# Full attention with projections from split operands, layer norm sequence by sequence, and a bank of its own for the sums

## What was changed

The query, key and value weights and the normalised, turned input are split into high and low fp32r parts, and each projection is three products of those. Layer norm is done for one sequence in the run-in; the others are normalised and turned inside the rounds, in the second round of the sequence before. Four of the eight v projections of the first sequence move into round 0. The sums get a PSUM bank of their own, pv keeps one bank of its two, and two of the four reciprocals of a round move behind a projection in VectorE's order. In the run-in, the maxima of round 0 alternate between two pairs of banks. Buffers are reused for the added probabilities.

```diff
 def full_plan(pairs):
 
-    plan = [("proj", g, k) for g in range(2) for k in range(2)]
-    plan += [("max", 0, j) for j in range(TPC)] + [("maxT", 0)] + [("v", 0, u) for u in range(2 * TPC)]
+    plan = [("stats", 0), ("scaled", 0), ("ln", 0), ("proj", 0, 0), ("proj", 0, 1), ("max", 0, 0), ("max", 0, 1)]
+    plan += [("proj", 1, 0), ("max", 0, 2), ("proj", 1, 1), ("max", 0, 3), ("v", 0, 0), ("v", 0, 1), ("maxT", 0)]
+    plan += [("v", 0, 2), ("v", 0, 3)]
     total = B * pairs
     for g in range(total + 1):
         c, n = divmod(g, pairs)
         now, nxt, nxt2, prev = g < total, g + 1 < total, g + 2 < total, g > 0
         v = [("v", c + 1, 2 * (n - 2) + i) for i in range(2)] if now and c + 1 < B and 2 <= n < 6 else []
+        first = [("v", 0, u) for u in range(4, 2 * TPC)] if g == 0 else []
+        stats = [("stats", c + 1)] if now and c + 1 < B and n == 0 else []
+        scaled = [("scaled", c + 1)] if now and c + 1 < B and n == 1 else []
+        ln = [("ln", c + 1)] if now and c + 1 < B and n == 1 else []
         o = [("out", c - 1, i) for i in range(TPC)] if now and c and n == 1 else []
         r = [("recip", g - 1, j) for j in range(TPC)] if prev else []
-        plan += [("sc", g, 0)] * now + [("max", g + 1, 0)] * nxt + [("pv", g - 1, 0)] * prev
+        plan += [("sc", g, 0)] * now + stats + [("max", g + 1, 0)] * nxt + [("pv", g - 1, 0)] * prev + first[0:2]
         plan += v[0:1] + o[0:2] + [("max", g + 1, 1)] * nxt
-        plan += [("sc", g, 1)] * now + [("pv", g - 1, 1)] * prev + [("max", g + 1, 2)] * nxt
+        plan += [("sc", g, 1)] * now + first[2:4] + [("pv", g - 1, 1)] * prev + [("max", g + 1, 2)] * nxt + scaled
         plan += v[1:2] + o[2:4] + [("sum", g - 1)] * prev + r[0:2]
-        plan += [("sc", g, 2)] * now + [("max", g + 1, 3)] * nxt + [("pv", g - 1, 2)] * prev + r[2:4]
-        plan += [("proj", g + 2, 0)] * nxt2
-        plan += [("sc", g, 3)] * now + [("maxT", g + 1)] * nxt + [("proj", g + 2, 1)] * nxt2
+        plan += [("sc", g, 2)] * now + [("max", g + 1, 3)] * nxt + [("pv", g - 1, 2)] * prev
+        plan += [("proj", g + 2, 0)] * nxt2 + r[2:4]
+        plan += [("sc", g, 3)] * now + [("maxT", g + 1)] * nxt + [("proj", g + 2, 1)] * nxt2 + ln
         plan += [("pv", g - 1, 3)] * prev + [("norm", g - 1)] * prev
...
         bank = lambda m, n=1: ctx.enter_context(nc.psum_tensor(f"{tag}_{m}", [P, n, S], F32))
         pj = [bank(f"odd_jobs{i}")[:, 0, :] for i in range(2)]
         p1, p2 = bank("for_max", 2), bank("scores", 2)
-        po = [bank(f"pv{i}")[:, 0, :] for i in range(2)]
-        ln = LayerNorm(sh, ctx, tag, [p2[:, i, :] for i in range(2)])
+        both = bank("pv_and_sums", 2)
+        po, ps_sum = both[:, 0, :], both[:, 1, :]
+        ln = LayerNorm(sh, ctx, tag)
+        w_hi, w_lo = ({m: sb(f"{m}_{part}", [P, heads * dh], F32R) for m in WEIGHTS} for part in ("hi", "lo"))
+        x_hi, x_lo = (sb(f"xnT_{m}", [P, 2, S], F32R) for m in ("hi", "lo"))
...
-        added = sb("probs_added", [P, 2, 2, S])
-        acc = sb("probs_sum", [P, 2, 2, S])
+        added = [w[m].rearrange("p (x n) -> p x n", x=2) for m in ("wq", "wk")]
+        acc = sh.xnT[:, :].rearrange("p (g x n) -> p g x n", g=2, x=2)
...
+            if what == "ln":
+                return s_xlo, item[1] + 1
...
+        def max_bank(g, j):
+            return both if g == 0 and j % 2 else p1
+
+        def split_product(out, stationary, moving):
+            for part, (a, b) in enumerate(((0, 0), (1, 0), (0, 1))):
+                last = nc.tensor.matmul(out, stationary[a], moving[b], start=(part == 0), stop=(part == 2))
+            return last
...
+            def low_weights(k):
+                m, half = chunks[k]
+                at = slice(half * S, (half + 1) * S)
+                pool.wait_ge(s_whi, k + 1)
+                nc.gpsimd.tensor_tensor(w_lo[m][:, at], w[m][:, at], w_hi[m][:, at].bitcast(F32),
+                                        ALU.subtract).then_inc(s_wlo, 1)
+
+            pool.wait_ge(sh.wsem[stage], 16)
+            nc.gpsimd.memset(negmax[:, :, :, :], 0.0).then_inc(s_const, 1)
+            ln.rstd_of(pool, 0)
+            low_weights(0)
+            low_weights(1)
...
+            for k in range(2, len(chunks)):
+                low_weights(k)
+            pool.wait_ge(s_wlo, len(chunks))
...
+                if n == 0 and c + 1 < B:
+                    ln.rstd_of(pool, c + 1)
+                if n == PAIRS // 2:
+                    add_bias(c)
...
+                if what == "ln":
+                    ln.turned(pe, item[1], odd_bank(item))
...
+                    m, at = WEIGHTS[k], slice(n * P, (n + 1) * P)
+                    pe.wait_ge(s_wlo, split_at[m, n * P // S])
+                    pe.wait_ge(s_xlo, c + 1)
+                    split_product(ps, (w_hi[m][:, at], w_lo[m][:, at]),
+                                  (x_hi[:, c % 2, :], x_lo[:, c % 2, :])).then_inc(s_proj, 1)
...
+                    pe.wait_ge(s_wlo, split_at["wv", half])
+                    pe.wait_ge(s_xlo, c + 1)
+                    rows, at = slice(i * P, (i + 1) * P), slice(half * S, (half + 1) * S)
+                    split_product(ps, (x_hi[:, c % 2, rows], x_lo[:, c % 2, rows]),
+                                  (w_hi["wv"][:, at], w_lo["wv"][:, at])).then_inc(s_v, 1)
...
-                    if j == 0 and g >= 2:
-                        pe.wait_ge(s_norm, g - 1)
+                    if j == 0 and g:
+                        pe.wait_ge(s_norm, g)
+                    if j == 0 and not g:
+                        pe.wait_ge(s_neg, TPC)
                     for x in range(2):
-                        last = nc.tensor.matmul(po[g % 2][x * dh:(x + 1) * dh, :],
+                        last = nc.tensor.matmul(po[x * dh:(x + 1) * dh, :],
...
                     g = item[1]
-                    ps = odd_bank(item)
                     pe.wait_ge(s_acc, g + 1)
+                    if g:
+                        pe.wait_ge(s_rec, TPC * g)
+                    if not g:
+                        pe.wait_ge(s_neg, TPC)
                     for x in range(2):
-                        last = nc.tensor.matmul(ps[x * dh:(x + 1) * dh, :], ones[:, :], acc[:, g % 2, x, :],
+                        last = nc.tensor.matmul(ps_sum[x * dh:(x + 1) * dh, :], ones[:, :], acc[:, g % 2, x, :],
...
+            for m, half in chunks:
+                at = slice(half * S, (half + 1) * S)
+                nc.scalar.copy(w_hi[m][:, at], w[m][:, at]).then_inc(s_whi, 1)
             for item in plan:
                 what = item[0]
-                if what == "proj":
+                if what == "ln":
+                    c = item[1]
+                    act.wait_ge(ln.s_T, c + 1)
+                    nc.scalar.copy(x_hi[:, c % 2, :], pj[fills[item] % 2]).then_inc(s_xhi, 1)
...
-            dve.wait_ge(s_bvo, 1)
-            nc.vector.tensor_tensor(bo[:, :], po[0][:, 0:D], w["bo"], ALU.add).then_inc(s_bo, 1)
-            dve.wait_ge(s_const, 5)
             for item in plan:
                 what = item[0]
-                if what == "proj":
+                if what == "stats":
+                    ln.stats_of(dve, item[1])
+                elif what == "ln":
+                    c = item[1]
+                    dve.wait_ge(s_xhi, c + 1)
+                    nc.vector.tensor_tensor(x_lo[:, c % 2, :], pj[fills[item] % 2], x_hi[:, c % 2, :].bitcast(F32),
+                                            ALU.subtract).then_inc(s_xlo, 1)
+                elif what == "scaled":
+                    ln.scaled(dve, item[1])
...
-                    nc.vector.reciprocal(recip[:, at], pj[fills["sum", g] % 2][:, at]).then_inc(s_rec, 1)
+                    nc.vector.reciprocal(recip[:, at], ps_sum[:, at]).then_inc(s_rec, 1)
```

More of the change, by code:

```diff
@@ L216, in rstd_of, with turned, copied @@
                                 ALU.pow).then_inc(self.s_rstd, 1)
-    def turned(self, pe, c):
-        if c >= 2:
-            pe.wait_ge(self.ready, c - 1)
+    def turned(self, pe, c, ps=None):
+        if ps is None:
+            ps = self.ps[c % 2]
+            if c >= 2:
+                pe.wait_ge(self.ready, c - 1)
         for i in range(TPC):
             pe.wait_ge(self.s_xn, c * TPC + i + 1)
-            last = self.sh.nc.tensor.transpose(self.ps[c % 2][:, i * P:(i + 1) * P], self.xn_tile(c, i),
+            last = self.sh.nc.tensor.transpose(ps[:, i * P:(i + 1) * P], self.xn_tile(c, i),
                                                self.sh.ident[:, :])
         last.then_inc(self.s_T, 1)
-    def copied(self, act, c):
+    def copied(self, act, c, ps=None):
         nc = self.sh.nc
         act.wait_ge(self.s_T, c + 1)
-        dst, ps = self.sh.xnT[:, c * S:(c + 1) * S], self.ps[c % 2][:, :]
+        dst, ps = self.sh.xnT[:, c * S:(c + 1) * S], self.ps[c % 2][:, :] if ps is None else ps
         if self.split:
@@ L2136, in full_attention @@
     SLOTS = 3
+    WEIGHTS = ("wq", "wk", "wv")
     with ExitStack() as ctx:
@@ L2157, in full_attention @@
```

(82 more changed lines are left out.)

## What the kernel has to compute

```python
x = x + _L3_attn_ref(_layernorm(x, axis=-1), L3_attn_Wq, ..., L3_attn_bo)

def _L3_attn_ref(x, Wq, bq, Wk, bk, Wv, bv, Wo, bo):
    EMB, H, DH = 128, 16, 64
    B, S, E = x.shape

    def proj(W, b):
        return (jnp.einsum('bse,de->bsd', x, W) + b).reshape(B, S, H, DH).transpose(0, 2, 1, 3)
    q, k, v = proj(Wq, bq), proj(Wk, bk), proj(Wv, bv)
    scores = jnp.einsum('bhsd,bhtd->bhst', q / jnp.sqrt(jnp.float32(DH)), k)
    attn = jax.nn.softmax(scores, axis=-1)
    out = jnp.einsum('bhst,bhtd->bhsd', attn, v)
    out = out.transpose(0, 2, 1, 3).reshape(B, S, H * DH)
    return jnp.einsum('bsd,ed->bse', out, Wo) + bo
```

## Baseline

| what | before |
|---|---|
| time, median of 3 runs | 1937.91 us (1936.89 to 1940.28) |
| the profiled execution: time, span | 1941.68 us, 1939.9 us |
| TensorE busy | 1581.1 us (82%) |
| VectorE busy | 1151.8 us (59%) |
| ScalarE busy | 806.6 us (42%) |
| GpSimd busy | 788.7 us (41%) |
| full attention: reduction to maxima, x128 | 1211 ns each on VectorE |
| reciprocals, x128 | 921 ns each on VectorE |
| additions of probabilities, x64 | 2366 ns each on GpSimd |
| exponentials, x128 | 1023 ns each on ScalarE |

### Its profile

The page is one execution under the profiler, slowest core; times in us unless marked ns, Lnnn a source line. Parts: engine busy times, 40 slices in busy tenths (PEclk is TensorE's granted clock), DMA queues, the critical chain, the costliest instruction groups (busy, mean ns, idle before and its releaser), DMA issues. The chain is left out here.

```text
span 1939.9 us, 25105 instructions
## 1 busy us (share of the span) xinstructions
PE 1581.1 (82%) x9222; PEld 911.5 (47%) x9222; DVE 1151.8 (59%) x2847; ACT 806.6 (42%) x1175; POOL 788.7 (41%) x832
## 2 busy tenths in 40 slices
PE   3677578799987999299997799799999999995084
PEld 2455456544445777144444577533443433433053
DVE  6665697578856765668872423356667667664102
ACT  4562334146654544336653433254344344340041
POOL 5441444322226655512223523244444445453623
PEclk8787699569987999559988899899999999996597
DMA  2000000100000000200000100000000000005123
GB/s 73 1 2 1 29 0 1 74 1 1 2 1 21 1 1 1 123 1 1 2 1 1 46 1 0 1 0 1 1 1 1 1 1 1 1 1 185 42 65 90
DMA packets 20825, 37.57 MB, mean 19 GB/s; under 512 B 1760, under 2 KB 18144, under 8 KB 19552
## 3 DMA queue, kind: packets, MB, share of 16 engines
q1 hardware_dynamic: 18656, 31.76, 4.7%
q0 software_dynamic: 2048, 4.21, 0.7%
HBM read 26.50 MB, written 9.47 MB: 19 GB/s over the span
## 5 line engine op out<-in xcount | busy, mean ns | idle before, releaser
L1857 DVE CUSTOM_DVE_ANT_0 s_masked_scores<-s_for_max,s_mask_qk 128x128 bf16<-128x128 f32 (+3 forms) x512 | 227.7, 488 | 64.7 <-PE s_for_max L1693 61.0
L2211 POOL TENSOR_TENSOR s_probs_added<-s_probs 128x1024 f32<-128x1024 f32 x64 | 151.4, 2366 | 273.2 <-ACT s_probs L2347 273.2
L1649 POOL TENSOR_SCALAR_AFFINE_SELECT s_probs<-s_probs 128x256 f32<-128x256 f32 x256 | 100.9, 406 | 315.7 <-ACT s_probs L1794 250.6
L2347 ACT ACTIVATE s_probs<-s_scores 128x1024 f32<-128x1024 f32 x128 | 131.0, 1023 | 197.1 <-PE s_scores L2285 197.0
L2371 DVE TENSOR_REDUCE s_negmax<-s_for_max 128x2 f32<-128x1024 f32 x128 | 155.1, 1211 | 83.9 <-PE s_for_max L2259 83.4
L1138 POOL TENSOR_TENSOR s_hidden_lo<-s_hidden,s_hidden_hi 128x512 fp32r<-128x512 f32 x108 | 142.5, 1320 | 119.4 <-ACT s_hidden_hi L1249 119.4
L1693 PE MATMUL s_for_max<-s_k_stack,s_q_stack 32*128 32x128 f32 (+3 forms) x512 | 138.3, 444 | 32.7 <-DVE s_max_wide L1857 26.2
L1693 PEld LDWEIGHTS s_for_max<-s_k_stack,s_q_stack 32*128 32x128 f32 x512 | 69.2, 206 | 170.4 <-DVE s_max_wide L1857 113.9
L2296 PE MATMUL s_pv<-s_probs,s_v 128*64 128x512 f32 x512 | 139.1, 624 | 0.0
L1794 ACT ACTIVATE s_probs<-s_scores 128x1024 f32<-128x1024 f32 x128 | 126.9, 1022 | 23.9 <-PE s_scores L1714 20.3
L2378 DVE RECIPROCAL s_recip<-s_odd_jobs 128x128 f32<-128x128 f32 x128 | 112.3, 921 | 23.6 <-PE s_odd_jobs L2306 23.6
(11 more groups left out here) (424 smaller groups left out, 3629.8 us busy)
## 6 DMA issues: line engine op xcount, KB each, us to landing
s_w<-extra SPq DMA_DIRECT2D x2, 2048.0 KB, 10.0
wbuf<-w SPq DMA_DIRECT2D x1, 3460.0 KB, 10.8
s_probs<-extra SPq DMA_DIRECT2D x1, 2898.0 KB, 9.7
wbuf<-w SPq DMA_DIRECT2D x1, 2888.0 KB, 14.6
wbuf<-w SPq DMA_DIRECT2D x1, 2124.0 KB, 7.9
dispatched<-s_empty_slots SPq DMA_DIRECT2D x1, 2064.0 KB, 15.9
s_rows<-dispatched SPq DMA_DIRECT2D x8, 258.0 KB
expert_rows<-s_empty_slots SPq DMA_DIRECT2D x1, 2048.0 KB, 21.5
```

Of the source, the lines that this page charges most:

```text
L1649: last = nc.gpsimd.affine_select(out=diag, in_=diag, compare_op=ALU.is_ge, fill=0.0, base=0, pattern=[[0, diag.shape[1]], [1, P]], channel ...
L1857: last = nc.vector.tensor_tensor_reduce(out=junk[:, m % 2, at:at + n], in0=p1[m % 2][:, at:at + n], in1=mask[:, S - n:S], scale=1.0, scala ...
L2211: nc.gpsimd.tensor_tensor(added[:, half, :, :], probs[:, g % 2, 2 * half, :, :], probs[:, g % 2, 2 * half + 1, :, :], ALU.add).then_inc(s_ ...
L2347: nc.scalar.activation(probs[:, g % 2, j, :, :], p2[:, :, :], ACT.Exp, scale=dh ** -0.5).then_inc(s_exp, 1)
```

## Timing with the edit

New time over old: 0.985, so faster.

| what | before | after |
|---|---|---|
| time, median | 1939.1 us (1936.89 to 1941.56, 4 runs) | 1909.51 us (1908.18 to 1911.17, 4 runs) |
| span of the profiled execution | 1939.9 us | 1909.4 us |
| TensorE busy | 1581.1 us | 1561.3 us |
| VectorE busy | 1151.8 us | 1162.6 us |

The ratio is 0.985, with a 95% interval of 0.9832 to 0.9867: 29.6 us less by the medians. The forecast was 1905 us, with a range of 1886 to 1921 us.

The account below looks back on a forecast made before the run. The prediction took TensorE to bound the rounds of full attention. Its terms, 22 + 9 - 3 + 15 - 9 - 3 = 31 us saved, led to a likeliest 1905 us, range 1886 to 1921 us.

Parts of the forecast that it names:

- inside the rounds TensorE is the bound, so work taken from it counts: Full attention rounds: TensorE busy 222.90 of 228.00 us at clock 1.00, so work taken from it comes off the end.
- three split products save 0.37 us of a projection, 31 us in all: Projections in rounds: 1.06 us becomes about 0.69; about 22 us from projecting twice in 30 rounds, 9 from 24 v projections.
- the sums' bank and the single pv bank are even, 3 us off: Rounds: removing 0.18 us idle before turned maxima offsets about 0.3 us of pv waiting for normalisation; 3 us taken off.
- the first scores 15 us earlier, for one sequence normalised instead of four, four v products fewer and two pairs of banks for the maxima: Run-in, before the first round: these three changes together should bring the first scores some 15 us earlier.
- the give-back: Rounds: normalising three sequences there costs about 3 us each, 9 in the sum, and four v products in the first round 3.

## Afterwards

### Why the prediction was right, and where its sum was not

The time fell by 29.6 us, to 1909.51 us; 1905 us was forecast from a sum of 31 us (taken off the 1937.91 us known then, that is 1906.9 us). The direction held, and so did the reason that TensorE is the bound in the rounds. That the total came so near is in good part luck: the terms were off on both sides, and the errors evened out.

The largest single part of the gain is not the cheaper products that the change is named for, but a move in VectorE's order: two of the four reciprocals of a round now stand behind the low part of the first projection, so that the bank of the second projection is released earlier. With that one move undone and everything else kept, a plain round (one without v products, outputs or layer norm) grew from 13.37 to 13.84 us and the time from 1909.51 to 1924.69 us (by the ratios to before, 0.0071, 13.8 us); with the sums' own bank undone as well it was 1926.41 us, 15.3 us. Next come the order of the run-in (undone: 1919.1 us, 9.1 us by the ratios) and the split products (undone: 1918.5 us, 7.6 us net). These three kernels ran on the same chip, and the runs of the first (1923.8 to 1925.3 us) lie above all runs of the other two (1917.5 to 1921.2 us), which can't be told apart.

The order and the split need each other. A plain round took 14.00 us before, 13.84 with the split alone, 13.69 with bank and order alone and 13.37 with both. In the rounds, undoing either costs about the same, 13.9 us for the order (3.1 of them in one round, the second) and 13.1 for the split; the split is worth less in the time because the first scores come 5.4 us earlier without it. Alone, bank and order brought 0.9963 of the time of before, 7 us, and the split 0.9986 with an interval up to 1.0002. So the costs of undoing are not shares that could be added up. Two things stay open: the layer norm by sequence was never undone by itself, and whether the move in VectorE's order needs the bank for the sums was not tried.

**Right: inside the rounds TensorE is the bound, so work taken from it counts.** It was busy 223.57 of 227.80 us in a stretch of rounds after, 222.90 of 228.00 before, at a granted clock of 1.00 in both. It counts, though, only where no wait behind it takes it back: with the split alone, the 0.16 us saved at the first projection of a round turned into a longer wait of the turned maxima for reciprocals (0.35 us instead of 0.18).

**Wrong in size: three split products save 0.37 us of a projection, 31 us in all.** The step compared 1.06 us, the span of a fp32 projection between rows of other work, with three times 0.23 us, the distance of split products in an unbroken row of their like. The first holds the price of turning to another form of work and back, about 0.2 us, the second doesn't: one fp32 product between other work took 1.05 us, and a second one right behind it only 0.86 more. In place, a split projection takes 0.90 us, so 0.16 us are saved, and undoing the split cost the rounds 13.1 us, not 31. On top, the run-in was longer with the split: 23.2 us with it, 17.8 without, where the granted clock was 1.00 throughout instead of 0.83 and 0.59; how much of that is the splitting's own work was not parted from the clock. The Trainium skill (FP8 and Floating Point Precision, section TensorE Precision Notes) says that true fp32 takes four passes through the array. The trace agrees roughly, with 0.86 us for a further fp32 product against 0.23 us for an fp32r one. The Trainium skill (TensorEngine Tiling (Array Packing), section Key Properties) says that a change of the tiling mode drains TensorE. The trace agrees as far as the first 128-row product after pv products of 64 columns leads the next by 0.34 us, and the second the third by 0.23; that a drain is the reason no run shows.

**Wrong: the sums' bank and the single pv bank are even, 3 us off.** This was the term that hid the main cause. The prediction took the recorded 0.18 us of idle time before the turned maxima for the whole price of the old order, and feared 0.3 us of waiting for the normalisation. That wait doesn't occur in the rounds: the normalisation ended at 1485.29 us and the pv product began at 1485.47. And the old order's price is more than its idle row: from the scores to the second projection 1.95 us passed before, 1.64 after, and 1.63 with bank and order alone, so the price was 0.31 us per plain round, of which the trace shows 0.18 as idle. With the split it is dearer still, 0.47 us per plain round: before, VectorE was busy without a gap for 6.2 us up to the low part that releases the second projection, so an earlier end of the first projection could not bring the second one forward.

**Right in size: the first scores 15 us earlier, for one sequence normalised instead of four, four v products fewer and two pairs of banks for the maxima.** They came 13.5 us earlier in the stage. With projections, maxima and v products one kind after the other, and one pair of banks for the maxima, they came 9.0 us later. The layer norm can be read from two kernels that both split and both have that old order: with all four sequences normalised ahead the run-in took 40.2 us, with one 32.1 us, 8.1 less, at different granted clocks, so this is an estimate. Against the two stands the split, which the term left out: by itself it made the run-in of before 3.6 us longer.

**Too dear: the give-back.** Nine us were set for the layer norm of three sequences in the rounds. The round with the statistics took 14.04 us against 13.37, the rounds with outputs 21.37 us with turning and 20.54 without, the second round of all 14.76: 1.5, 1.5 and 1.4 us, 4.4 us in all without round 0, whose statistics weren't parted from its other work. The four v products in round 0 cost 1.3 us (11.88 against 10.55), not 3.

So 31 us for the split stood too high by more than half, the 3 us off for the waits should have been a gain, and the give-back was about twice too large: the first error put the forecast too low, the other two put it too high.

### What to carry to other kernels

Where one engine is nearly full and others feed it in a ring, look at the order on the engine that releases its banks, not only at the idle time that the full one shows: a chain without a gap on the second engine is a bound in waiting, and it eats the next saving. Compare the cost of two forms of an operation in the same place, from the start of the operation to the start of the next one of another kind. Undo each part of a change that carries several, and try the named part alone.

### What the runs showed that was not expected

A short wait cost more than its idle row. With the reciprocals moved back ahead of the low part, the second projection started 0.48 us later after the turned maxima (0.98 instead of 0.50 us), while the row shows an idle of 0.32 us. In an unbroken stream the next product starts before the row ahead has ended (1482.21 us, where the turned maxima's row ends at 1482.37), and that lost overlap is not in the idle time.

The shorter run-in ran at a lower clock. In the changed kernel, TensorE was busy 5.35 of 10.90 us at its start at a granted clock of 0.83, and then 11.26 of 12.20 us at 0.59; from 1242.0 to 1245.4 us it was busy throughout and stood at 0.50, the lower of its two levels. Split products that are 0.23 us apart in the rounds were 0.43 us apart there:

```profile
1245.66 0.63 PE L2205 MATMUL s_odd_jobs<-s_wv_hi,s_xnT_lo 128*128 128x512 f32 x1
1246.09 0.63 PE L2205 MATMUL s_odd_jobs<-s_wv_lo,s_xnT_hi 128*128 128x512 f32 x1
```

The same run-in without the split was granted 1.00 throughout (busy 13.53 of 17.80 us). So part of what the reordered run-in could give is lost at the slower clock. Why it was granted there is not settled here.
